# Three of eight output blocks of a gated layer finished by another engine, in another order

## The chip, the cores and the metric

The kernel runs on the 8 cores of one Trainium2 chip, each core with its own tokens and no exchange between cores. The metric is the device time in microseconds of the slowest core. The engines of a core are TensorE (PE in the rows), VectorE (DVE), ScalarE (ACT), GpSimd (POOL) and SyncE (SP); each runs its own instructions in order, and they meet by semaphores (`wait_ge` and `then_inc`). SP and ScalarE issue the transfers named here.

## The reference

For x of 2 x 8192 tokens x 1024, float32:

```
xn = layernorm(x)
s  = (layernorm-like normed retention(xn Wq, xn Wk, xn Wv) * sigmoid(xn Wg)) @ Wo + bo
h  = gelu(xn @ w1 + b1)                  # 1024 -> 4096
y  = h @ w2 + b2                         # 4096 -> 1024
out = x + s * silu(y)
```

Each core computes 2048 tokens of it. The attention part leaves s in a DRAM tensor `s_scr`. The kernel computes silu(y) as y * (1 + tanh(y/2)) / 2, with the half already in s.

## The kernel before

The feed-forward part takes the 2048 tokens in two groups (g = 0, 1) of 1024. Both matrix products are done with seven block products in place of eight (a Strassen-like scheme).

**First product.** For n = 16 g to 16 g + 15, in pairs, TensorE runs stage 1, 2 and 3 of n and n+1 (`stage1`, `stage2`, `stage3`). Stage 1 reads sums of weight blocks that VectorE makes (`w_comb(n)`, three sums, and `w_comb2(n)`, the two sums A6 and A7) and token blocks, which are also added beforehand (`x_comb(g, b)`, five of them, in the tile `xc`). The products of n lie in three of the eight PSUM banks `pF` (n even: 4, 5, 6; n odd: 7, 0, 1). Stage 2 of n waits for ScalarE's copy of one bank (`m5_copy`, L953), its second half for VectorE's first sum E (`ew`, L652, then W, L657). Stage 3 waits for ScalarE's Gelu (`hidden2`, L959).

**Second product.** `second(g)` runs seven products of 64 matmuls, with sums of hidden blocks from VectorE (`h_comb`). It leaves 16 output blocks of 128 x 512, f = 16 g to 16 g + 15. Blocks 0 to 7 of a group are final in banks after the third and fourth product; blocks 8 to 11 (C22, banks 4 to 7) after the sixth, blocks 12 to 15 (banks 0 to 3) one after the other in the seventh. For the last eight VectorE first adds a term kept in `wac` (`y_last`, L703) into one of two tiles `yb`. That sum is what frees the bank for the next group: stage 1 of n=16 waits for three such sums (block 10), that of n=17 for six (block 13).

**Finishing a block f.** It goes through four engines:

```
ACT   tanh_half(f)   th[f%2] = tanh(y/2)        waits g_fi >= f-1  (finish of f-2 over)
DVE   silu2(f)       th = (th + 1) * y          L710
POOL  finish(f)      th = th * s                L1134, signals g_mu
                     x  = th + x                L1137, signals g_fi
ACT   store_block(f) out block <- x             L990
```

ScalarE's queue has tanh of f, then the store of f-1, then tanh of f+1. SP loads s (`sf` tiles) and x (`xf` tiles) of a block (`load_block`, L447 and L450) into places that earlier blocks used: tiles of their own, parts of `xc`, and parts of the tokens `xnT`. Each load waits for the earlier user (`g_mu` for s, the store's landing `d_out` for x), and the loads of weights for the next stages (`load_slot`, L409) stand in the same queue.

**Order around the seam.** On VectorE, in the tail of group 0: tanh products of blocks 4 to 7 with the five `x_comb` of group 1 between them (the first waits for the stores of blocks 0 to 3), `w_comb(16)`, then sum 8, and for f = 9 to 14 sum f, product f-1, with `w_comb(17)`, `w_comb2(16)` and `w_comb2(17)` behind f = 9, 10 and 11; then sum 15 and products 14 and 15. ScalarE goes from tanh 15 to the copy for n=16, store 14, the copy for n=17, store 15, and the Gelus of n=16. In group 1 nothing follows; block 31 is done by `last_block` on VectorE in two halves of 256 columns (sum L723, times s L726, tanh product L729, plus x L732), with ScalarE's two tanh halves (L1026) between. The halves are stored by ScalarE (L1031) and SP (L472).

Of the kernel before, what the change touches and what calls it, by code (L numbers as in the profile page):

```python
# [10 lines left out]
ALU = mybir.AluOpType  # L11
# [20 lines left out]
def build_nc():  # L32
# [33 lines left out]
    def SEM(name):  # L66
        return st.enter_context(nc.semaphore(name))
# [245 lines left out]
    v_si = SEM("v_si")  # L313
    g_mu = SEM("g_mu")
    g_fi = SEM("g_fi")
    v_last = SEM("v_last")
    d_last = [SEM("d_last%d" % i) for i in range(2)]
    a_last = SEM("a_last")
# [27 lines left out]
    def splace(f):  # L346
        g, l = f // 16, f % 16
        p = l if l < 12 else l - 8
        return p, (2 * g + (1 if l < 12 else 2)) if 4 <= p <= 7 else g + 1

    def cplace(c):

# [5 lines left out]
    def sync_prog(e):  # L358
# [82 lines left out]
        def load_block(f):  # L441
            cc, ns = place(f)
            o = 1024 * cc + 512 * ns
            (px, kx), (pb, kb) = xplace(f), splace(f)
            if kb > 1:
                e.wait_ge(g_mu, f - 7 if f % 16 >= 12 else 16)
            e.dma_start(out=sf[pb][:, :], in_=s_scr[:, o:o + 512]).then_inc(d_sf[pb], 16)  # L447
            if kx > 1:
                e.wait_ge(d_out[px], 16 * (kx - 1))
            e.dma_start(out=xf[px][:, :], in_=xseg[:, o:o + 512]).then_inc(d_xf[px], 16)  # L450
# [17 lines left out]
                    load_block(f)  # L468
        for f in range(27, 32):
            load_block(f)  # L470
        e.wait_ge(v_last, 6)
        e.dma_start(out=out[128 * 11:128 * 12, 256:512],  # L472
                    in_=xf[xplace(31)[0]][:, 256:512]).then_inc(d_last[1], 16)
        for p in range(11):
            if p == xplace(31)[0]:
                e.wait_ge(d_out[p], 16 * (xplace(31)[1] - 1))
# [6 lines left out]
    def vector_prog(e):  # L483
# [222 lines left out]
        def silu2(f):  # L706
# [3 lines left out]
            e.scalar_tensor_tensor(th[f % 2][:, :], th[f % 2][:, :], 1.0, y[:, :],  # L710
                                   ALU.add, ALU.mult).then_inc(v_si, 1)

        def last_block():

            x, t, y, s = xf[xplace(31)[0]], th[1], yb[1], sf[splace(31)[0]]
# [72 lines left out]
        for g in range(2):  # L788
# [37 lines left out]
            for i in range(8):  # L826
                silu2(16 * g + i)
                if i in (5, 6):
                    h_comb(g, 13 + i)
                if g == 0 and i >= 4:  # L830
                    if i == 4:
                        e.wait_ge(g_mu, 4)
                        for p in range(4):
                            e.wait_ge(d_out[p], 16)
                    x_comb(1, i - 4)
            if g == 0:
                x_comb(1, B7)
                w_comb(16)
            y_last(16 * g + 8)
            for f in range(16 * g + 9, 16 * g + 15):  # L840
                y_last(f)
                silu2(f - 1)
                if f == 9:
                    w_comb(17)
                if f == 10:
                    w_comb2(16)
                if f == 11:
                    w_comb2(17)
            if g == 0:
                y_last(15)  # L850
                silu2(14)
                silu2(15)
            else:
                silu2(30)
                last_block()


    def scalar_prog(e):
# [116 lines left out]
        def tanh_half(f):  # L975
            i, k = f % 4, f % 16 // 4
            if k < 2:
                e.wait_ge(t_f, 28 * (f // 16) + (12, 16)[k] + i + 1)
                y = (pF[4 + i], pF[i])[k]
            else:  # L980
                e.wait_ge(v_fy, 8 * (f // 16) + 4 * (k - 2) + i + 1)
                y = yb[f % 2]
            if f >= 2:
                e.wait_ge(g_fi, f - 1)
            e.activation(th[f % 2][:, :], y[:, :], AF.Tanh, scale=0.5).then_inc(a_th, 1)  # L985

        def store_block(f):
            cc, ns = place(f)
            e.wait_ge(g_fi, f + 1)
            e.dma_start(out=out[128 * cc:128 * cc + 128, 512 * ns:512 * ns + 512],  # L990
                        in_=xf[xplace(f)[0]][:, :]).then_inc(d_out[xplace(f)[0]], 16)

        for g in range(2):
# [23 lines left out]
                e.copy(wac[:, 512 * i:512 * i + 512], pF[i][:, :]).then_inc(a_wc, 1)  # L1017
            for f in range(16 * g, 16 * g + 16 - g):
                tanh_half(f)
                if f > 16 * g and f != 15:  # L1020
                    store_block(f - 1)

        e.wait_ge(g_fi, 30)
        for h in range(2):
            e.wait_ge(v_fy, 16 + h)
            e.activation(th[1][:, 256 * h:256 * h + 256], yb[1][:, 256 * h:256 * h + 256],  # L1026
                         AF.Tanh, scale=0.5).then_inc(a_last, 1)
            if h == 0:
                store_block(30)
        e.wait_ge(v_last, 3)  # L1030
        e.dma_start(out=out[128 * 11:128 * 12, 0:256],  # L1031
                    in_=xf[xplace(31)[0]][:, 0:256]).then_inc(d_last[0], 16)


    def gpsimd_prog(e):
# [92 lines left out]
                    x_scale(c + 5)  # L1128

        def finish(f):  # L1130
            o = th[f % 2][:, :]
            e.wait_ge(d_sf[splace(f)[0]], 16 * splace(f)[1])
            e.wait_ge(v_si, f + 1)
            e.tensor_tensor(o, o, sf[splace(f)[0]][:, :], ALU.mult).then_inc(g_mu, 1)  # L1134
            e.wait_ge(*xload(f))
            e.wait_ge(g_mu, f + 1)
            e.tensor_tensor(xf[xplace(f)[0]][:, :], o, xf[xplace(f)[0]][:, :], ALU.add).then_inc(g_fi, 1)  # L1137

        r_scale(NC - 1)
        for f in range(31):  # L1140
            finish(f)


    def tensor_prog(e):
# [531 lines left out]
```

## Time and profile before

| | us |
|---|---|
| median of 3 runs (lowest to highest) | 890.18 (888.98 to 892.29) |
| the profiled execution, its own time | 888.43 |
| its span on the slowest core (core 7) | 886.9 |
| spans of the eight cores | 881.8 to 886.9 |
| TensorE busy | 827.0 (93%) |
| VectorE busy | 561.4 (63%) |
| ScalarE busy | 297.4 (34%) |
| GpSimd busy | 327.1 (37%) |

A span runs from the first to the last instruction that the profiler recorded on a core; the time of the execution is a little longer. Times in rows are microseconds from the start of the span, on core 7 unless a row group says otherwise. The granted clock of TensorE is 0.98 of full speed in the mean and lies at 0.7 in the slice of 22 us that holds the seam between the groups.

### The profile page before, as it was taken

How to read it: one execution, taken by the hardware profiler on the slowest of the kernel's cores; microseconds unless marked ns; L12 is line 12 of the kernel's file. 1: busy time of each engine (PE TensorE's matmuls, PEld its weight loads, DVE VectorE, ACT ScalarE, POOL GpSimd, SP SyncE). 2: the span in 40 equal slices, each digit the busy share in tenths (PEclk: the TensorE clock that was granted, in tenths of full speed). 3: DMA queues.
4: the chain of work that ended last, by engine and by line, in shares of the span. 5: the costliest groups of instructions: out<-in, count | busy, mean ns of one | idle time of the engine just before them, and what ended most of it. 6: DMA issues, size and time to landing. Idle time of an engine off the chain costs nothing.

```text
span 886.9 us, 15449 instructions; the slowest of 8 cores (881.8 to 886.9 us)
## 1 busy us (share of the span) xinstructions
PE 827.0 (93%) x5080; PEld 423.6 (48%) x5080; DVE 561.4 (63%) x863; ACT 297.4 (34%) x451; POOL 327.1 (37%) x455
## 2 busy tenths in 40 slices
PE   3998898999999999999988999999996999999994
PEld 1553464666655555556443444444442444444441
DVE  4845425777777766766887778642386778645144
ACT  2742122334333333333325465310112555510111
POOL 3431132766656677765500000000678000000467
PEclk9999999999999999999999999999997999999998
DMA  8999979566666767666542223497686333379574
GB/s 220 319 258 206 182 136 186 133 172 169 184 183 177 182 148 206 180 148 148 160 167 67 100 96 96 127 291 227 200 234 200 98 96 96 96 232 313 163 230 155
DMA packets 85485, 154.77 MB, mean 175 GB/s; under 512 B 5920, under 2 KB 51232, under 8 KB 84768
## 3 DMA queue, kind: packets, MB, share of 16 engines
q1 hardware_dynamic: 76896, 125.26, 47.3%
q0 software_dynamic: 3616, 19.67, 14.8%
q10 hardware_dynamic: 4896, 8.85, 2.6%
q8 instruction: 44, 0.72, 0.3%
q14 instruction: 33, 0.27, 0.1%
HBM read 141.97 MB, written 39.85 MB: 205 GB/s over the span
## 4 chain that ended last, share of the span: by engine, by line
PE 71%; DMA 12%; POOL 6%; DVE 5%; issue 5%; SPq 1%; ACT 0%; DVEq 0%; POOLq 0%; ACTq 0%
PE pF L1146 41%; PE pR L1146 24%; DMA xp<-xpre 4%; DMA btS<-btr 3%; DMA WvS<-Wv 2%; PE pM L1146 2%; DMA s_scr<-sst 2%; POOL th L1134 1%; PE pC L1146 1%; PE pS L1146 1%; DMA wr<-w1b 1%; DVE bnX L497 1%; POOL xf L1137 1%; PE pT L1325 1%; DVE Pm L577 1%
## 5 line engine op out<-in xcount | busy, mean ns | idle before, releaser
L1146 PE MATMUL pF<-wr,U 128*128 128x512 bf16 x640 | 138.8, 379 | 0.0
L1134 POOL TENSOR_TENSOR th<-th,xc 128x512 f32<-128x512 f32 x8 | 10.1, 1266 | 302.3 <-DVE th L710 302.3
L1146 PEld LDWEIGHTS pF<-wr,U 128*128 128x128 bf16 x640 | 62.7, 98 | 75.5
L1146 PE MATMUL pF<-xc,wc 128*128 128x512 bf16 x384 | 91.5, 381 | 0.1
L1146 PE MATMUL pF<-xnT,wc 128*128 128x512 bf16 x256 | 62.9, 390 | 6.9 <-DVE wac L667 2.7
L682 DVE TENSOR_TENSOR U<-hT 128x2048 bf16<-128x2048 bf16 x40 | 49.5, 1259 | 31.1 <-PE pF L1146 29.1
L1146 PE MATMUL pF<-xc,wr 128*128 128x512 bf16 x256 | 59.3, 386 | 6.0 <-ACT wac L953 6.0
L1146 PE MATMUL pM<-XH 128*128 128x512 bf16 (+3 forms) x288 | 48.9, 332 | 15.7 <-ACT XH L864 15.7
L1146 PE MATMUL pR<-WgS,xnT 128*128 128x512 bf16 x256 | 59.6, 386 | 3.0 <-DVE Vb L559 3.0
L1146 PE MATMUL pR<-xnT,WqS 128*128 128x256 bf16 x512 | 60.2, 277 | 0.0
L1146 PEld LDWEIGHTS pF<-xc,wc 128*128 128x128 bf16 x384 | 37.7, 98 | 46.5 <-issue 2.1
L1146 PE MATMUL pF<-wr,hT 128*128 128x512 bf16 x256 | 58.0, 380 | 0.0
L1146 PE MATMUL pR<-WkS,xnT 128*128 128x512 bf16 x256 | 57.9, 379 | 0.0
L1146 PE MATMUL pR<-WvS,xnT 128*128 128x512 bf16 x256 | 57.9, 379 | 0.0
L1146 PE MATMUL pR<-WoS,AT 128*128 128x512 bf16 x248 | 56.3, 380 | 0.0
L577 DVE SCALAR_TENSOR_TENSOR Pm<-pC,mask 128x512 bf16<-128x512 f32 x64 | 41.2, 686 | 23.7 <-PE pC L1146 23.4
L1146 PEld LDWEIGHTS pR<-xnT,WqS 128*128 128x128 bf16 x512 | 49.8, 100 | 8.0
L985 ACT ACTIVATE th<-pF 128x512 f32<-128x512 f32 x16 | 9.6, 597 | 121.2 <-PE pF L1146 96.1
L930 ACT COPY KT<-pT 128x1024 bf16<-128x1024 bf16 x16 | 16.2, 1012 | 93.7 <-PE pT L1359 93.7
L1146 PEld LDWEIGHTS pM<-XH 128*128 128x128 bf16 x288 | 26.3, 99 | 37.9 <-issue 19.1
L1146 PEld LDWEIGHTS pF<-xnT,wc 128*128 128x128 bf16 x256 | 25.4, 100 | 39.0 <-issue 11.0
L1146 PEld LDWEIGHTS pF<-xc,wr 128*128 128x128 bf16 x256 | 25.3, 99 | 37.3 <-issue 8.4
(162 smaller groups left out, 1438.7 us busy)
## 6 DMA issues: line engine op xcount, KB each, us to landing
wr<-w2b SPq DMA_DIRECT2D x56, 512.0 KB, 4.5
pl<-w SPq DMA_DIRECT2D x32, 512.0 KB, 9.2
wr<-w1b SPq DMA_DIRECT2D x32, 512.0 KB, 4.4
w2b<-po SPq DMA_DIRECT2D x32, 448.0 KB, 8.5
xp<-xpre SPq DMA_DIRECT2D x24, 512.0 KB, 13.0
w1b<-w POOLq DMA_DIRECT2D x16, 512.0 KB, 8.9
s_scr<-sst SPq DMA_DIRECT2D x15, 512.0 KB, 10.6
xs<-xseg SPq DMA_DIRECT2D x14, 512.0 KB, 13.8
```

Source lines behind the costliest of these rows:

```text
L497: e.bn_stats(bnX[:, k + 6 * h:k + 6 * h + 6], xs[p][:, 512 * h:512 * h + 512]).then_inc(v_xb, 1)
L577: e.scalar_tensor_tensor(Pm4[:, 4 * ab:4 * ab + 4, hh, :], pC[hh][:, :].rearrange("p (q n) -> p q n", n=128), float(D ** (-128 * c)), mask ...
L682: e.tensor_tensor(U[su % 6][:, :].rearrange("p (k t) -> p k t", t=512), p, r, op).then_inc(v_u, 1)
L930: e.copy(KT[:, :], pT[:, :]).then_inc(a_kt, 1)
L985: e.activation(th[f % 2][:, :], y[:, :], AF.Tanh, scale=0.5).then_inc(a_th, 1)
L1134: e.tensor_tensor(o, o, sf[splace(f)[0]][:, :], ALU.mult).then_inc(g_mu, 1)
L1137: e.tensor_tensor(xf[xplace(f)[0]][:, :], o, xf[xplace(f)[0]][:, :], ALU.add).then_inc(g_fi, 1)
L1146: return e.matmul(o, l, r, start=start, stop=stop, skip_group_check=True, **kw)
L1325: i = e.transpose(bank[:, 128 * k:128 * k + 128], Ab[:, 128 * k:128 * k + 128], ident[:, :])
```

## The change

Blocks 9, 11 and 15 of group 0, and 9 and 11 of group 1 (25 and 27), are finished by VectorE: `take_s` multiplies the sum in `yb` by s, in s's tile; `finish` of VectorE makes (th + 1) times that, again in s's tile, and adds it to x. (Block 31 is done by `last_block`, as before.) GpSimd finishes the others, and its product goes into s's tile too and no longer into `th`. So the tanh of block f waits only until `th` of f-2 has been read (`taken`), and the place of s is free only when the block is done (`done`). ScalarE stores block f-2 behind tanh f. The `x_comb` of group 1 wait for two stores each, or for what they overwrite, and not for all four at once. `w_comb(16)` moves behind blocks 8 and 9, `w_comb(17)`, `w_comb2(16)` and `w_comb2(17)` behind sums 12, 13 and 14. At the end SP stores block 30 and ScalarE both halves of block 31.

```diff
@@ -347,6 +348,21 @@
         g, l = f // 16, f % 16
         p = l if l < 12 else l - 8
         return p, (2 * g + (1 if l < 12 else 2)) if 4 <= p <= 7 else g + 1
+
+    def by_vector(f):
+
+        return f % 16 in (9, 11, 15)
+
+    def nth(f):
+
+        return sum(by_vector(j) == by_vector(f) for j in range(f + 1))
+
+    def taken(f):
+
+        return (v_si, f + 1) if by_vector(f) else (g_mu, nth(f))
+
+    def done(f):
+        return (v_fi, 2 * nth(f)) if by_vector(f) else (g_fi, nth(f))
 
     def cplace(c):
 
@@ -442,8 +458,10 @@
             cc, ns = place(f)
             o = 1024 * cc + 512 * ns
             (px, kx), (pb, kb) = xplace(f), splace(f)
-            if kb > 1:
-                e.wait_ge(g_mu, f - 7 if f % 16 >= 12 else 16)
+            if f % 16 >= 12:
+                e.wait_ge(*done(f - 8))
+            elif f >= 16:
+                e.wait_ge(*done(pb + 8 if 4 <= pb <= 7 else pb))
             e.dma_start(out=sf[pb][:, :], in_=s_scr[:, o:o + 512]).then_inc(d_sf[pb], 16)
             if kx > 1:
                 e.wait_ge(d_out[px], 16 * (kx - 1))
@@ -468,9 +486,9 @@
                     load_block(f)
         for f in range(27, 32):
             load_block(f)
-        e.wait_ge(v_last, 6)
-        e.dma_start(out=out[128 * 11:128 * 12, 256:512],
-                    in_=xf[xplace(31)[0]][:, 256:512]).then_inc(d_last[1], 16)
+        e.wait_ge(*done(30))
+        e.dma_start(out=out[128 * 10:128 * 11, 0:512],
+                    in_=xf[xplace(30)[0]][:, :]).then_inc(d_out[xplace(30)[0]], 16)
         for p in range(11):
             if p == xplace(31)[0]:
                 e.wait_ge(d_out[p], 16 * (xplace(31)[1] - 1))
@@ -709,6 +727,22 @@
             e.wait_ge(a_th, f + 1)
             e.scalar_tensor_tensor(th[f % 2][:, :], th[f % 2][:, :], 1.0, y[:, :],
                                    ALU.add, ALU.mult).then_inc(v_si, 1)
+
+        def take_s(f):
+
+            s = sf[splace(f)[0]][:, :]
+            e.wait_ge(d_sf[splace(f)[0]], 16 * splace(f)[1])
+            e.wait_ge(v_fy, 8 * (f // 16) + f % 16 - 7)
+            e.tensor_tensor(s, yb[f % 2][:, :], s, ALU.mult).then_inc(v_fi, 1)
+
+        def finish(f):
+            s, x = sf[splace(f)[0]][:, :], xf[xplace(f)[0]][:, :]
+            e.wait_ge(a_th, f + 1)
+            e.wait_ge(v_fi, 2 * nth(f) - 1)
+            e.scalar_tensor_tensor(s, th[f % 2][:, :], 1.0, s, ALU.add, ALU.mult).then_inc(v_si, 1)
+            e.wait_ge(*xload(f))
+            e.wait_ge(v_si, f + 1)
+            e.tensor_tensor(x, s, x, ALU.add).then_inc(v_fi, 1)
 
         def last_block():
 
@@ -828,30 +862,40 @@
                 if i in (5, 6):
                     h_comb(g, 13 + i)
                 if g == 0 and i >= 4:
-                    if i == 4:
-                        e.wait_ge(g_mu, 4)
-                        for p in range(4):
-                            e.wait_ge(d_out[p], 16)
+
+                    if i < 6:
+                        e.wait_ge(d_out[2 * i - 8], 16)
+                        e.wait_ge(d_out[2 * i - 7], 16)
+                    else:
+                        e.wait_ge(*done(2 * i - 11))
                     x_comb(1, i - 4)
             if g == 0:
                 x_comb(1, B7)
-                w_comb(16)
-            y_last(16 * g + 8)
-            for f in range(16 * g + 9, 16 * g + 15):
+            for f in (16 * g + 8, 16 * g + 10):
                 y_last(f)
-                silu2(f - 1)
-                if f == 9:
-                    w_comb(17)
-                if f == 10:
-                    w_comb2(16)
-                if f == 11:
-                    w_comb2(17)
+                y_last(f + 1)
+                take_s(f + 1)
+                silu2(f)
+                finish(f + 1)
+                if f == 8:
+                    w_comb(16)
+            y_last(16 * g + 12)
+            if g == 0:
+                w_comb(17)
+            silu2(16 * g + 12)
+            y_last(16 * g + 13)
+            if g == 0:
+                w_comb2(16)
+            silu2(16 * g + 13)
+            y_last(16 * g + 14)
+            if g == 0:
+                w_comb2(17)
+            silu2(16 * g + 14)
             if g == 0:
                 y_last(15)
-                silu2(14)
-                silu2(15)
+                take_s(15)
+                finish(15)
             else:
-                silu2(30)
                 last_block()
 
 
@@ -981,12 +1025,12 @@
                 e.wait_ge(v_fy, 8 * (f // 16) + 4 * (k - 2) + i + 1)
                 y = yb[f % 2]
             if f >= 2:
-                e.wait_ge(g_fi, f - 1)
+                e.wait_ge(*taken(f - 2))
             e.activation(th[f % 2][:, :], y[:, :], AF.Tanh, scale=0.5).then_inc(a_th, 1)
 
         def store_block(f):
             cc, ns = place(f)
-            e.wait_ge(g_fi, f + 1)
+            e.wait_ge(*done(f))
             e.dma_start(out=out[128 * cc:128 * cc + 128, 512 * ns:512 * ns + 512],
                         in_=xf[xplace(f)[0]][:, :]).then_inc(d_out[xplace(f)[0]], 16)
 
@@ -1017,19 +1061,19 @@
                 e.copy(wac[:, 512 * i:512 * i + 512], pF[i][:, :]).then_inc(a_wc, 1)
             for f in range(16 * g, 16 * g + 16 - g):
                 tanh_half(f)
-                if f > 16 * g and f != 15:
-                    store_block(f - 1)
-
-        e.wait_ge(g_fi, 30)
+                if f >= 16 * g + 2:
+                    store_block(f - 2)
+        store_block(29)
+
+        e.wait_ge(*taken(29))
         for h in range(2):
             e.wait_ge(v_fy, 16 + h)
             e.activation(th[1][:, 256 * h:256 * h + 256], yb[1][:, 256 * h:256 * h + 256],
                          AF.Tanh, scale=0.5).then_inc(a_last, 1)
-            if h == 0:
-                store_block(30)
-        e.wait_ge(v_last, 3)
-        e.dma_start(out=out[128 * 11:128 * 12, 0:256],
-                    in_=xf[xplace(31)[0]][:, 0:256]).then_inc(d_last[0], 16)
+        for h in range(2):
+            e.wait_ge(v_last, 3 * h + 3)
+            e.dma_start(out=out[128 * 11:128 * 12, 256 * h:256 * h + 256],
+                        in_=xf[xplace(31)[0]][:, 256 * h:256 * h + 256]).then_inc(d_last[h], 16)
 
 
     def gpsimd_prog(e):
@@ -1128,17 +1172,18 @@
                     x_scale(c + 5)
 
         def finish(f):
-            o = th[f % 2][:, :]
+            s, x = sf[splace(f)[0]][:, :], xf[xplace(f)[0]][:, :]
             e.wait_ge(d_sf[splace(f)[0]], 16 * splace(f)[1])
             e.wait_ge(v_si, f + 1)
-            e.tensor_tensor(o, o, sf[splace(f)[0]][:, :], ALU.mult).then_inc(g_mu, 1)
+            e.tensor_tensor(s, th[f % 2][:, :], s, ALU.mult).then_inc(g_mu, 1)
             e.wait_ge(*xload(f))
-            e.wait_ge(g_mu, f + 1)
-            e.tensor_tensor(xf[xplace(f)[0]][:, :], o, xf[xplace(f)[0]][:, :], ALU.add).then_inc(g_fi, 1)
+            e.wait_ge(g_mu, nth(f))
+            e.tensor_tensor(x, s, x, ALU.add).then_inc(g_fi, 1)
 
         r_scale(NC - 1)
-        for f in range(31):
-            finish(f)
+        for f in range(32):
+            if not by_vector(f):
+                finish(f)
 
 
     def tensor_prog(e):
```

## Rows read from the trace of the kernel before

**Rows 1.** The page, part 1: busy us, share of the span, instructions.
```profile
PE 827.0 (93%) x5080; PEld 423.6 (48%) x5080; DVE 561.4 (63%) x863; ACT 297.4 (34%) x451; POOL 327.1 (37%) x455
```

**Rows 2.** Timeline of TensorE at the seam: start, duration, idle before and releaser.
```profile
665.66 1.89 PE L1146 MATMUL pF<-xnT,wc 128*128 128x512 bf16 x8
...
671.06 3.41 PE L1146 MATMUL pF<-xnT,wc 128*128 128x512 bf16 x8 [2.64 <-DVE yb L703]
...
681.37 5.10 PE L1146 MATMUL pF<-xc,wr 128*128 128x512 bf16 x16 [6.04 <-ACT wac L953]
686.55 3.61 PE L1146 MATMUL pF<-xc,wc 128*128 128x512 bf16 x16
```

**Rows 3.** The same timeline of core 5.
```profile
676.74 6.42 PE L1146 MATMUL pF<-xc,wr 128*128 128x512 bf16 x16 [7.57 <-ACT wac L953]
```

**Rows 4.** Timeline of all engines, blocks 12 to 15 of the seam.
```profile
674.51 0.69 DVE L710 SCALAR_TENSOR_TENSOR th<-th,yb 128x512 f32<-128x512 f32 x1 [1.64 <-ACT th L985]
674.58 1.75 POOL L1137 TENSOR_TENSOR xf<-th,xf 128x512 f32<-128x512 f32 x1
...
676.41 0.34 ACTq L990 DMA_DIRECT2D out<-xf  x1
676.90 0.63 ACT L985 ACTIVATE th<-yb 128x512 f32<-128x512 f32 x1 [2.49 <-POOL xf L1137]
...
680.02 0.63 ACT L985 ACTIVATE th<-yb 128x512 f32<-128x512 f32 x1 [2.49 <-POOL xf L1137]
680.55 0.57 ACT L953 COPY wac<-pF 128x512 f32<-128x512 f32 x1
```

**Rows 5.** The same timeline once stage 2 of n=16 runs.
```profile
681.36 0.68 DVE L652 TENSOR_TENSOR wac<-pF,wac 128x512 f32<-128x512 f32 x1
...
685.28 0.34 ACTq L990 DMA_DIRECT2D out<-xnT  x1
...
685.72 0.69 ACT L959 ACTIVATE hT<-pF,cstS 128x512 bf16<-128x512 f32 x1 [2.00 <-PE pF L1146]
```

**Rows 6.** The same timeline: VectorE and GpSimd side by side.
```profile
660.19 1.26 POOL L1137 TENSOR_TENSOR xnT<-th,xnT 128x512 f32<-128x512 f32 x1
660.25 1.48 DVE L639 TENSOR_TENSOR wc<-wr 128x512 bf16<-128x512 bf16 x1
...
664.87 1.27 POOL L1137 TENSOR_TENSOR xnT<-th,xnT 128x512 f32<-128x512 f32 x1
...
665.53 1.16 DVE L710 SCALAR_TENSOR_TENSOR th<-th,yb 128x512 f32<-128x512 f32 x1
```

**Rows 7.** The same timeline, x combinations to the first sums.
```profile
650.13 3.90 DVE L627 TENSOR_TENSOR xc<-xnT 128x2048 bf16<-128x2048 bf16 x2
...
653.09 2.07 POOL L1137 TENSOR_TENSOR xnT<-th,xnT 128x512 f32<-128x512 f32 x1
...
655.37 0.43 DVE L638 TENSOR_TENSOR wc<-wr 128x512 bf16<-128x512 bf16 x1 [1.34 <-DMA wr<-w1b]
...
656.38 1.28 DVE L703 TENSOR_TENSOR yb<-wac,pF 128x512 f32<-128x512 f32 x2
```

**Rows 8.** The same timeline: a store's issue and the load that waited for it.
```profile
650.82 0.34 ACTq L990 DMA_DIRECT2D out<-xf  x1
...
658.64 0.33 SPq L450 DMA_DIRECT2D xf<-xseg  x1
```

**Rows 9.** Timeline of VectorE and SP at the end.
```profile
858.70 0.69 DVE L703 TENSOR_TENSOR yb<-wac,pF 128x512 f32<-128x512 f32 x1 [2.30 <-PE pF L1146]
...
877.86 0.69 DVE L710 SCALAR_TENSOR_TENSOR th<-th,yb 128x512 f32<-128x512 f32 x1 [2.42 <-ACT th L985]
...
881.47 1.30 DVE L732 TENSOR_TENSOR xnT<-xnT,th 128x256 f32<-128x256 f32 x1
...
882.69 0.41 DVE L723 TENSOR_TENSOR yb<-wac,pF 128x256 f32<-128x256 f32 x1
...
884.81 0.34 SPq L472 DMA_DIRECT2D out<-xnT  x1
```

More of the change, by code:

```diff
@@ L315, in build_nc @@
     g_fi = SEM("g_fi")
+    v_fi = SEM("v_fi")
     v_last = SEM("v_last")
```

## The prediction

> **What bounds the kernel now.** I read the page first. TensorE is busy for 93% of the span [rows 1], so only the places where TensorE waits, and what follows its last product, can move the time. The change touches two. One is the seam between the two token groups, where eight output blocks are finished while the next group's first products want their banks and ScalarE. The other is the end, after the last product.
>
> The timeline of TensorE gives the seam [rows 2]. The last product of group 0 ends at 665.66 us. The first half of the next pair, stage 1 of n=16, runs at once. Stage 1 of n=17 waits 2.64 us for VectorE's sum of block 13, and stage 2 of n=16 waits a further 6.04 us for ScalarE's copy. Stage 2 then takes 5.10 us for 16 matmuls, since the granted clock is at its half level (0.427 us a matmul against 0.216); it ends at 686.47. On another core the same 16 take 6.42 us [rows 3].
>
> Who is late there is seen in the timeline of the other engines [rows 4]. GpSimd's add of one block takes 1.75 us, since VectorE's tanh product runs beside it; with the multiplication (1.27 us) and the hops a block takes 3.12 us. ScalarE's next tanh waits for the add, because the product still lies in th. So eight blocks pass at GpSimd's pace, and the tanh of block 15 starts only at 680.02; the copy stands right behind it.
>
> The timeline once stage 2 runs [rows 5] shows two more holders: VectorE's first sum E at 681.36, and the store of block 15, which holds ScalarE until 685.28, so that the first Gelu ends at 686.41 and stage 3 starts at 686.55.
>
> At the end the same 3.12 us pace sets VectorE's tanh product of block 30 (877.86), and the last half block's add waits a GpSimd operation out (1.30 us) [rows 9].
>
> **Prices, all from rows.** VectorE's operation on 128x512 f32 takes 0.69 us and lets the next begin after 0.64 [rows 7]. The rows show that an operation of VectorE with both inputs in SBUF and one of GpSimd don't run together. VectorE's tanh product that waits ends 0.55 us after GpSimd's (665.53+1.16 against 664.87+1.27), a bf16 sum 0.28 us after (660.25+1.48 against 660.19+1.26) [rows 6]. GpSimd's add that waited ends 1.13 us after VectorE's operation (674.58+1.75 against 674.51+0.69) [rows 4]. They take turns: GpSimd slipped in between two bf16 sums of VectorE that follow each other directly [rows 6]. A tanh is 0.63 us, ScalarE's issue of a store 0.34 [rows 4], a hop between engines about 0.1 (the gaps between these rows).
>
> **Change, part 1: three of eight blocks by VectorE.** Removed from GpSimd at the seam are six operations, 3 x 2 x 1.13 = 6.8 us of the shared time. VectorE gains take_s and the add, six operations of 0.55 to 0.69 us; its tanh product only changes its partner from y to s. The trace has no 128x512 take_s or add on VectorE; the nearest rows are the halves of the last block (1.30 us when it waited) and the full tanh product. The lower end is 0.55, the upper 0.69 alone; where it waits I use GpSimd's end + 0.55. The shared time falls by 3 x (2.26 - 1.10) = 3.5 us a group. That isn't the gain, since the order of VectorE's queue counts.
>
> The Trainium skill has a rule against this edit: in Perfetto Trace Analysis, Optimizing Scalar/DVE Operations, it says of the two engines that share the read port that "offloading operations between those two might not help". By the rule the sum would be nought; by the rows' turns it is what follows, and the rule is a rival below.
>
> **Part 2: product in s's place, and tanh released by it.** Tanh of f now waits for the multiplication of f-2 and not for the add. That takes one add (1.13 to 1.75 us) off the cycle. In exchange the stores of f-2 stand behind tanh f.
>
> **Part 3: the order.** The weight sums of n=16 go behind blocks 8 and 9. The sum of block 8 then starts when the x combinations end, at 654.03, and not at 656.38 [rows 7]; the sums' transfer, which cost a wait of 1.34 us, has long landed. The five x combinations themselves start up to 2.2 us earlier, but h_comb between them still waits for TensorE's product, and they share turns with GpSimd. Replayed with the prices above I get their end at 654.03 again, so I take nothing for it.
>
> **The seam, step by step** (ends, us): sums 8 and 9 655.36, take_s 9 656.16, tanh product 8 656.75, product 9 657.4, GpSimd mult 8 658.5, VectorE add 9 659.1, GpSimd add 8 660.2. Then weight sums 16 661.2, sums 10 and 11 662.45, take_s 663.2, products 10 and 11 664.5, mult 10 665.6, add 11 666.2, sum 12 beside add 10 (667.3), weight sums 17 668.3, product 12 668.9, sum 13 669.5. Stage 1 of n=17 can start at 669.65 instead of 671.06. Then mult 12 670.3, the two sums A6 and A7 of n=16 with GpSimd's add between them 671.95, product 13 672.6, sum 14 673.3, mult 13 674.1, the two sums of n=17, again with an add between, 675.75, product 14 676.4, sum 15 677.05, tanh 15 677.8, store 13 678.2, copy 678.8. Stage 2 starts at 679.05, 2.3 us earlier than 681.37.
>
> Not all of it stays. Behind sum 15 VectorE now has take_s, product and add of block 15 ahead of E of n=16. They take turns with mult 14 (677.8) and add 14 (679.5), so add 15 ends at about 680.9 and E at 681.6. The first four matmuls of stage 2 at half clock are over at 680.75; the next four wait for E until 681.75, which costs 1.0 us. The store of block 15 holds ScalarE only until about 681.3, so the first Gelu is no longer what stage 3 waits for. With the same half clock over the restart stage 3 starts 2.3 - 1.0 = 1.3 us earlier. Bounds of the seam: nothing, if two further turns are lost (2 x 1.13 is more than 1.3), and 3.6 us if no turn falls between the two pairs of bf16 sums (2 x 1.13 more). I take 1.3, where the turns fall as in [rows 6].
>
> **The end.** Sum 24 starts at 858.70 [rows 9]. By the same turns: product 26 866.65, product 27 867.3, mult 26 868.4, add 27 869.0, add 26 870.1. Product 28 then ends at 871.1, mult 28 872.4, product 29 873.2, add 28 874.3, mult 29 875.7, product 30 876.25 (before 878.55). Add 29 ends at 877.4, the first half's take_s 877.7, mult 30 878.8, its product 879.1, add 30 880.2, its add 880.5. The second half's sum starts at 880.45 instead of 882.69 and goes on as in the rows. The last store is issued at 882.5 instead of 884.81; that is 2.3 us. ScalarE issues it instead of SP, and SP stores block 30, both free by then. Bounds: 1.0 us, if one of the last turns is lost (1.26), and 3.5, if one more is won.
>
> **Moved transfers.** Store 6 moves from 650.82 behind tanh 8, to 655.5. SP's load of x for block 13 waited for that store to land at 658.64, 7.8 us after its issue [rows 8]; it would now go at 663.3 at the latest. Behind it in SP's queue are x and s of 14 and 15 and the w1 loads from 664.79 on, which come about 1.5 us later. The longest landing here is about 7.8 us, so x of 13 is there by 671.1; add 13 needs it at 674.3. Cover 3 us; without it the seam loses what it exceeds. The weights of n=18 are summed after 683. I count nought.
>
> **Sum.** 1.3 + 2.3 = 3.6 us. The profiled execution took 888.43 us (its span 886.9), so 884.8 for it. It lies 1.75 us under the median of the runs, 890.18; from that median the forecast is 886.6 us (-0.4%).
>
> **Rivals.** (A) As worked out: 886.6, own range 885.7 to 888. Chance 0.50. (B) More comes: VectorE wins the turns in its pairs of sums (2.3 us), or the shorter pauses spare stage 2 its half clock (5.10 us against 16 x 0.216 = 3.5 us, 1.6 us). That gives 884.3 to 885.0. For it: one core's and another's stage 2 differ by 1.3 us [rows 2, 3]. Against: TensorE's pause before stage 2 is 6.6 us in my steps, longer than the 6.04 after which the clock was at half. Chance 0.25. (C) Nothing comes, as the two engines only exchange turns: each of VectorE's three extra operations a block waits a full GpSimd operation (1.26) and the 3.12 us pace stays: 889 to 890.2. The rule quoted above would give this. For it: 1.30 us for a half-block add in rows 9. Against: with three blocks moved GpSimd stands idle before products 10 and 12, and shared time falls 3.5 us. Chance 0.17. (D) Slower: VectorE, now first in both chains, loses a mult and an add (2.5 us) instead of one operation at each of its added operations. Six at the seam and four at the end would give 10 x 1.26 = 12.6 us, so 899.2 if all do; it decides by more than 0.5% once seven of the ten do (8.8 us against 3.6 + 4.45). Against: no row shows VectorE waiting two operations out. Chance 0.08.
>
> **From these to the numbers.** What a measurement of this kernel can tell from no change is about 0.5%, 4.45 us. Faster by more (under 885.7) is B and the near end of A: 0.29. Slower by more is D: 0.08. The rest, 0.63, is no difference. The range reaches from B's 883.5, where both its gains come in part, to C's 890.6.
>
> **What would show it.** Stage 1 of n=17 waits about 1.2 us for VectorE; stage 2 of n=16 starts some 13.4 us after the last product of group 0 (before 15.7) and has a wait of about 1 us for E inside; tanh 15 waits for VectorE's sum, no longer for GpSimd's add; the last store is issued 24 us after sum 24 starts (before 26.1); VectorE's new 128x512 operations last 0.7 alone and up to 1.8 waiting. Wrong it would be if TensorE waits elsewhere, if x of block 13 or 14 comes late, or if VectorE's E of n=16 comes after 683.

## The result and the profile after

| | median us | runs | ratio to before, beside it |
|---|---|---|---|
| before | 891.12 | 7 | |
| after | 887.07 | 7 | 0.9951, 95% interval 0.9929 to 0.9973 |
| before, second time | 890.84 | 17 | |
| after, second time | 886.61 | 12 | 0.9950, 95% interval 0.9932 to 0.9968 |

The change makes the kernel 0.5% faster, 4.4 us of 891 (2.4 to 6.3 by the first interval), small, but clear of no change in both measurements. The forecast was 3.6 us. One execution of the changed kernel in each measurement (993.83 us in the first) and one of the kernel before in the second ran with one die of the chip at a lower granted clock; the medians count them, the ratios do not.

The page after, slowest core (core 6): busy time, share of the span, instructions.

```profile
span 885.2 us, 15363 instructions; the slowest of 8 cores (877.2 to 885.2 us)
...
PE 822.2 (93%) x4988; PEld 423.5 (48%) x5080; DVE 571.8 (65%) x873; ACT 297.5 (34%) x451; POOL 311.0 (35%) x445
```

VectorE has taken up 10 us and GpSimd has given up 16. The spans of the cores say little here: on core 6 the span is 885.2 us, against 885.3 before, though both places of the change became shorter on it. The first matmul of the next group comes at 666.64 us on this core after, and between 660.1 and 666.6 on the eight; before, between 661.2 and 665.7. That spread arises ahead of the change and hides it. So I measure three lengths that start inside the place of the change, on all eight cores, and take the mean:

- **restart**: from the first matmul of group 1 (stage 1 of n=16) to that of stage 2 of n=16
- **stage 3**: from the same point to the first matmul of stage 3 of n=16
- **end**: from the start of VectorE's sum of block 24 to the end of the last store's issue

| us | n=17's stage 1 | restart | stage 3 | end |
|---|---|---|---|---|
| before | 5.23 | 15.57 | 21.09 | 26.44 |
| after | 3.28 | 12.09 | 19.52 | 23.94 |
| after, second time | 3.27 | 12.08 | 19.61 | 24.08 |

The seam is 1.57 us shorter and the end 2.50, together 4.07; the runs say 4.4. All eight cores have the same restart and end after the change within 0.05 us (the second time the end is 0.3 longer on three cores). Their stage 3 lies between 19.14 and 20.31, and the kernel before has a restart between 15.10 and 16.36. After, TensorE's timeline at the seam (core 6), which answers to [rows 2]:

```profile
666.64 1.89 PE L1191 MATMUL pF<-xnT,wc 128*128 128x512 bf16 x8
...
669.94 1.89 PE L1191 MATMUL pF<-xnT,wc 128*128 128x512 bf16 x8 [0.54 <-DVE yb L721]
...
678.75 1.86 PE L1191 MATMUL pF<-xc,wr 128*128 128x512 bf16 x4 [6.06 <-ACT wac L997]
681.88 5.28 PE L1191 MATMUL pF<-xc,wr 128*128 128x512 bf16 x12 [1.26 <-DVE wac L670]
686.95 4.07 PE L1191 MATMUL pF<-xc,wc 128*128 128x512 bf16 x16
```

Stage 1 of n=17 waits 0.54 us for VectorE and no longer 2.64. Stage 2 starts 12.11 us after 666.64 (15.71 before), but now in two parts: four matmuls, a wait of 1.26 us for VectorE's E (L670), then twelve, which take 5.28 us where 12 x 0.216 = 2.6 would be full clock. Core 6 has the longest; on the other seven the twelve take 4.11 to 4.67 us. Before, sixteen took 5.10 on core 7.

Blocks 8 and 9 on VectorE and GpSimd, answering to [rows 6, 7]:

```profile
654.60 1.27 DVE L721 TENSOR_TENSOR yb<-wac,pF 128x512 f32<-128x512 f32 x2
...
657.19 0.68 DVE L742 SCALAR_TENSOR_TENSOR xnT<-th,xnT 128x512 f32<-128x512 f32 x1
657.42 1.58 POOL L1178 TENSOR_TENSOR xnT<-th,xnT 128x512 f32<-128x512 f32 x1 [1.61 <-DVE th L728]
657.98 1.57 DVE L745 TENSOR_TENSOR xnT<-xnT 128x512 f32<-128x512 f32 x1
659.14 1.53 POOL L1181 TENSOR_TENSOR xnT<-xnT 128x512 f32<-128x512 f32 x1
659.47 1.49 DVE L656 TENSOR_TENSOR wc<-wr 128x512 bf16<-128x512 bf16 x1
```

The order is the one that was replayed: product 9 (657.19), mult 8 held up by it (657.42, 1.58 us), VectorE's add 9 held up by mult 8 (657.98, 1.57 us), add 8 held up by that (1.53 us), the first weight sum held up in turn (1.49 us). A VectorE operation of 0.69 us takes 1.57 there. The Trainium skill states in SBUF — State Buffer, Who interferes with whom, that the port pair which these two engines share is an exclusive lock, and that a VectorE instruction with two SBUF inputs contends with a GpSimd instruction that reads SBUF. These rows agree with it.

Block 15 and the restart, answering to [rows 4, 5]:

```profile
673.42 1.18 DVE L663 TENSOR_TENSOR wc<-wr 128x512 bf16<-128x512 bf16 x1
674.46 1.26 POOL L1181 TENSOR_TENSOR xf<-sf,xf 128x512 f32<-128x512 f32 x1
674.52 1.48 DVE L664 TENSOR_TENSOR wc<-wr 128x512 bf16<-128x512 bf16 x1
...
676.52 0.67 DVE L721 TENSOR_TENSOR yb<-wac,pF 128x512 f32<-128x512 f32 x1
676.75 1.27 POOL L1178 TENSOR_TENSOR sf<-th,sf 128x512 f32<-128x512 f32 x1 [1.03 <-DVE th L728]
677.30 1.26 DVE L736 TENSOR_TENSOR sf<-yb,sf 128x512 f32<-128x512 f32 x1
677.35 0.63 ACT L1029 ACTIVATE th<-yb 128x512 f32<-128x512 f32 x1 [3.08 <-DVE yb L721]
677.42 0.34 ACTq L1034 DMA_DIRECT2D out<-xf  x1
677.91 0.58 ACT L997 COPY wac<-pF 128x512 f32<-128x512 f32 x1
...
678.66 1.56 DVE L742 SCALAR_TENSOR_TENSOR sf<-th,sf 128x512 f32<-128x512 f32 x1
...
680.33 0.69 DVE L745 TENSOR_TENSOR xnT<-sf,xnT 128x512 f32<-128x512 f32 x1
680.94 0.68 DVE L670 TENSOR_TENSOR wac<-pF,wac 128x512 f32<-128x512 f32 x1
681.10 0.34 ACTq L1034 DMA_DIRECT2D out<-xnT  x1
681.54 0.69 ACT L1003 ACTIVATE hT<-pF,cstS 128x512 bf16<-128x512 f32 x1 [0.71 <-DVE xnT L745]
```

The first three rows are the two weight sums of n=17 in the middle of this stretch, with a GpSimd add between them. Tanh 15 waits for VectorE's sum (676.52) and not for GpSimd's add. The copy (L997) follows at 677.91. Then VectorE still makes take_s, the product (678.66, 1.56 us, it waited for GpSimd) and the add (680.33) of block 15, and E comes only at 680.94. The Gelu at 681.54 no longer holds stage 3: it is over 4.7 us before stage 3 starts.

The end, answering to [rows 9]:

```profile
859.54 0.69 DVE L721 TENSOR_TENSOR yb<-wac,pF 128x512 f32<-128x512 f32 x1 [2.03 <-PE pF L1191]
...
875.47 1.42 DVE L728 SCALAR_TENSOR_TENSOR th<-th,yb 128x512 f32<-128x512 f32 x1 [0.88 <-ACT th L1029]
...
881.60 1.89 ACTq L1075 DMA_DIRECT2D out<-xnT  x2
...
882.64 0.42 DVE L766 TENSOR_TENSOR xnT<-xnT,th 128x256 f32<-128x256 f32 x1
```

The same add of the last half in the kernel before (core 7, to be counted from 858.70):

```profile
884.31 0.42 DVE L732 TENSOR_TENSOR xnT<-xnT,th 128x256 f32<-128x256 f32 x1
```

Product 30 ends 17.35 us after sum 24 starts (875.47 + 1.42 - 859.54), before 19.85. The last half's add starts after 23.10 instead of 25.61, and the last store's issue ends after 23.95 (881.60 + 1.89 - 859.54; the row holds both halves' issues) instead of 26.45.

### The profile page after: what moved, and what is told of

Its sections match the earlier page's. It is cut to its first block, busy times and chain, and to the rows that moved or that the text cites. A ratio compares the mean times of both kernels' runs of the same rounds, so it can differ in the third digit from the quotient of the medians.

```text
span 885.2 us, 15363 instructions; the slowest of 8 cores (877.2 to 885.2 us)
## 1 busy us (share of the span) xinstructions
PE 822.2 (93%) x4988; PEld 423.5 (48%) x5080; DVE 571.8 (65%) x873; ACT 297.5 (34%) x451; POOL 311.0 (35%) x445
## 3 DMA queue, kind: packets, MB, share of 16 engines
q0 software_dynamic: 3616, 19.67, 14.6%
## 4 chain that ended last, share of the span: by engine, by line
PE 73%; DMA 11%; DVE 7%; issue 5%; POOL 2%; SPq 1%; ACT 0%; DVEq 0%; ACTq 0%; POOLq 0%
PE pF L1191 39%; PE pR L1191 27%; DMA xp<-xpre 4%; DMA btS<-btr 3%; PE pM L1191 3%; DMA WvS<-Wv 2%; DMA s_scr<-sst 1%; PE pC L1191 1%; PE pS L1191 1%; DVE yb L721 1%; DVE xc L645 1%; PE pT L1404 1%; PE pT L1370 1%; PE pT L1265 1%; DVE bnP L505 1%
## 5 line engine op out<-in xcount | busy, mean ns | idle before, releaser
L1178 POOL TENSOR_TENSOR xc<-th,xc 128x512 f32<-128x512 f32 x8 | 10.1, 1262 | 307.0 <-DVE th L728 307.0
L1191 PE MATMUL pF<-xc,wr 128*128 128x512 bf16 x252 | 61.2, 395 | 7.5 <-ACT wac L997 6.1
L1191 PE MATMUL pF<-xnT,wc 128*128 128x512 bf16 x251 | 60.0, 379 | 5.2 <-DVE wac L685 2.7
L1191 PE MATMUL pR<-WgS,xnT 128*128 128x512 bf16 x240 | 57.0, 379 | 0.8
L1191 PE MATMUL pR<-WoS,AT 128*128 128x512 bf16 x235 | 53.3, 379 | 2.1 <-issue 2.1
L572 DVE TENSOR_TENSOR Kb<-pR,bkB 128x512 bf16<-128x512 f32 x32 | 22.0, 687 | 31.7 <-PE pR L1191 31.6
```

What stands on the lines that cost most here:

```text
L572: e.tensor_tensor(Kb[:, 512 * u:512 * u + 512], pR[u][:, :], bkB[:, 512 * u:512 * u + 512], ALU.add).then_inc(v_k, 1)
L1178: e.tensor_tensor(s, th[f % 2][:, :], s, ALU.mult).then_inc(g_mu, 1)
L1191: return e.matmul(o, l, r, start=start, stop=stop, skip_group_check=True, **kw)
```

## The experiments

Lengths are means over the eight cores of the profiled execution. "Sum" is what stage 3 and end together gained over before; "time" what the ratio says of 891 us, with its 95% interval as a ratio.

| kernel | n=17 | restart | stage 3 | end | sum | time | ratio |
|---|---|---|---|---|---|---|---|
| p2_alone | 4.42 | 14.15 | 19.82 | 26.18 | 1.5 | 1.6 | 0.9982 (0.9964 to 1.0000) |
| p3_alone | 3.06 | 14.61 | 19.92 | 26.46 | 1.2 | 1.3 | 0.9985 (0.9971 to 0.9999) |
| p23_no_moved_blocks | 2.59 | 13.54 | 19.36 | 26.17 | 2.0 | 2.2 | 0.9975 (0.9959 to 0.9991) |
| p12_old_order | 7.27 | 14.16 | 22.14 | 23.95 | 1.4 | 1.3 | 0.9985 (0.9972 to 0.9997) |
| seam_by_gpsimd | 2.59 | 13.55 | 19.38 | 24.33 | 3.8 | 5.1 | 0.9943 (0.9924 to 0.9962) |
| e_ahead | 3.27 | 12.09 | 17.33 | 23.95 | 6.3 | 5.6 | 0.9937 (0.9915 to 0.9959) |
| clock_kept | 3.28 | 12.13 | 18.63 | 23.95 | 5.0 | 5.6 | 0.9937 (0.9915 to 0.9958) |
| e_ahead_clock_kept | 3.28 | 12.13 | 16.70 | 23.95 | 6.9 | 7.4 | 0.9917 (0.9900 to 0.9935) |
| best | 3.28 | 12.11 | 15.56 | 24.08 | 7.9 | 6.8 | 0.9924 (0.9899 to 0.9949) |

The ratios of seam_by_gpsimd and e_ahead rest on four executions each, the others on five to twelve. The intervals reach 1.1 to 2.2 us to either side and can't part neighbours. The lengths can part more, though each comes from one execution. On the eight cores of one kernel restart and end lie within 0.4 us, except for p3_alone's restart (14.38 to 14.91). Stage 3 spreads by up to 1.7 us where stage 2 runs in part at the half clock. The expectations of the first four kernels below count the end to the start of the last issue, 0.34 us less than this table.

**Parts 2 and 3 alone, together, and part 3 undone.** By the edits:

```diff
 # p2_alone: the changed kernel, VectorE's order as before, and
-        return f % 16 in (9, 11, 15)
+        return f == 31
```
```diff
 # p3_alone: the kernel before, VectorE's tail
-                w_comb(16)
             y_last(16 * g + 8)
             for f in range(16 * g + 9, 16 * g + 15):
                 y_last(f)
+                if f == 12: w_comb(17)
+                if f == 13: w_comb2(16)
+                if f == 14: w_comb2(17)
                 silu2(f - 1)
+                if f == 10: w_comb(16)
```
```diff
 # p23_no_moved_blocks: the changed kernel with p3_alone's tail and
-        return f % 16 in (9, 11, 15)
+        return f == 31
```
```diff
 # p12_old_order: the changed kernel, weight sums moved
+            if g == 0: w_comb(16)          # ahead of sum 8
...
-                if f == 8: w_comb(16)
+                if f == 8: w_comb(17)      # behind blocks 8, 9
+                if f == 10: w_comb2(16); w_comb2(17)
```

> Part 2 alone (product in s's place, tanh released by it, stores of f-2), all blocks by GpSimd, old order of the weight sums. Measured by three lengths: stage 2 of n=16 after the first matmul of the next group (before 15.6 us, after 12.1, means of the cores), stage 3 (21.1 and 19.5), last store's issue after sum 24 (26.1 and 23.6). Theory Q (turns on the shared port and the order in each queue): tanh 15 no longer waits for add 13, so stage 2 at 13.9; but GpSimd's pace of 3.1 us a block stays, store 15 and the first Gelu come as late as before, so stage 3 at 20.5 to 21; end 25 to 26; time -0.5 to -1.5 us. Rival P (only the relief of GpSimd by the moved blocks counts): all three lengths as before the change, time unchanged.

> Part 3 alone: the kernel before with the weight sums of n=16 behind block 9 and those of n=17 spread behind sums 12 to 14. Theory Q: the chain of blocks starts 2.3 us earlier and keeps GpSimd's pace, so stage 2 at 13.3 to 14, stage 3 at 19 to 20, end 26.1 unchanged; time -1.5 to -2 us. Rival P: order of VectorE counts for nothing while GpSimd sets the pace: 15.6, 21.1, 26.1, time unchanged.

> The changed kernel with part 1 undone: all blocks by GpSimd, both other parts kept. Theory Q: both gains of the single parts add at the seam: stage 2 at 12 to 12.5, stage 3 at 19 to 19.5 (store 15 is late by GpSimd's pace), end 25 to 26; time about 1.5 us over the changed kernel, mostly at the end. Rival P: the three lengths go back to 15.6, 21.1 and 26.1, the whole gain of 4.4 us is lost.

> The changed kernel with part 3 undone: the weight sums of n=16 ahead of sum 8 and those of n=17 behind blocks 9 and 11. Theory Q: the chain starts 2.3 us later, stage 2 at 13.5 to 14.5, stage 3 at 20.5 to 21, end 23.6 as in the changed kernel; time 1 to 1.5 us over it. Rival P: as the changed kernel in all three lengths.

Theory P falls: without any moved block the restart is still 2.0 us earlier and stage 3 1.7 us. Theory Q holds in its directions, not in all its sizes. p2_alone brought stage 3 to 19.8 where I wrote 20.5 at the least. p3_alone left the restart at 14.6 where 14 was the most. p23's restart is 13.5, not 12 to 12.5: the two parts' gains at the restart (1.4 and 1.0) give 2.0 together. There GpSimd's pace is the limit: ScalarE's copy stands behind the store of block 13, which waits for GpSimd's add. p12 is worse than I expected at stage 3, 22.14, later than before the change, and by the ratios 3.0 us slower than the changed kernel where I wrote 1 to 1.5. Its chain of blocks starts 2.1 us later (sum 8 comes 9.97 us ahead of the first matmul on core 0, not 12.04), and the four sums A6 and A7 of n=16 and n=17, 2.4 us, stand ahead of sum 12. So stage 1 of n=17 starts only at 7.27.

TensorE in p23_no_moved_blocks (core 0), the row to set beside the changed kernel's:

```profile
665.87 1.89 PE L1184 MATMUL pF<-xnT,wc 128*128 128x512 bf16 x8
...
668.46 1.89 PE L1184 MATMUL pF<-xnT,wc 128*128 128x512 bf16 x8
...
679.41 5.96 PE L1184 MATMUL pF<-xc,wr 128*128 128x512 bf16 x16 [8.19 <-ACT wac L990]
```

Stage 2 starts 13.54 us after the first matmul and runs its sixteen matmuls in one piece; stage 3 follows 19.34 after it, 0.2 us sooner than the mean of the changed kernel, whose restart is 1.45 us ahead. The cores of the two kernels overlap there (19.21 to 19.61 and 19.14 to 20.31). So at the seam, in this order of the queues, the three moved blocks were worth nothing that these lengths can show. At the end the two moved there (25 and 27; block 31 was on VectorE already) are worth 2.2 us (26.17 against 23.94).

**Only the end by VectorE.** In group 0 all blocks by GpSimd in p23's order, in group 1 as changed:

```diff
-        return f % 16 in (9, 11, 15)
+        return f in (25, 27, 31)
```

> The changed kernel with VectorE finishing blocks only in group 1 (25 and 27); in group 0 GpSimd finishes all sixteen. Lengths as before: stage 2 and stage 3 of n=16 after the first matmul of the next group, and the last store's issue after sum 24. Theory S (the moved blocks are worth nothing at the seam, since what they give at the restart is lost in the wait for E, and 2.2 us at the end): 13.5, 19.4 and 23.9; time as the changed kernel within 0.5 us. Rival P (the moved blocks pay at the seam): stage 3 at 20.5 or later, time over 1 us longer.

Theory S holds at the seam, 13.55 and 19.38, and the ratio is that of the changed kernel or better. The end, 24.33, is 0.4 us over the forecast: product 28 starts 0.37 us later after sum 24 than in the changed kernel, and no row shows what it waits for. What limits the seam is another queue. ScalarE and TensorE (core 5):

```profile
678.40 0.59 ACT L1018 COPY wac<-pF 128x512 f32<-128x512 f32 x1 [1.51 <-POOL xf L1202]
...
683.62 0.34 ACTq L1055 DMA_DIRECT2D out<-xnT  x1
...
684.06 0.69 ACT L1024 ACTIVATE hT<-pF,cstS 128x512 bf16<-128x512 f32 x1 [1.99 <-POOL xnT L1202]
...
684.89 3.61 PE L1212 MATMUL pF<-xc,wc 128*128 128x512 bf16 x16
```

The copy (678.40) comes 1.4 us later than in the changed kernel, counted from the first matmul. Store 15 waits for GpSimd's add until 683.62; the Gelu behind it ends at 684.75, and stage 3 starts at 684.89, as before the change. On five cores stage 3 comes at 19.2 by this Gelu. On the other three (19.6 to 19.75) stage 2 itself takes longer, 6.2 to 6.4 us, at the half clock.

**E of n=16 ahead of block 15's product and add.**

```diff
                 take_s(15)
+                ew_e(16)        # the first sum of ew(16)
                 finish(15)
```

> The changed kernel with VectorE's sum E of n=16 ahead of the product and the add of block 15. Theory E (stage 2's second half waits 1.26 us for E, because block 15 stands ahead of it in VectorE's queue): that wait goes, stage 2 still at 12.1, stage 3 at 18.3 (19.5 less 1.3), time 1.2 us less than the changed kernel. Rival: the add of block 15 and the store on ScalarE that waits for it come later and the Gelu of n=16 becomes the limit, or W of n=16 and E of n=17 do: stage 3 stays at 19.2 to 19.6.

```profile
677.09 5.30 PE L1197 MATMUL pF<-xc,wr 128*128 128x512 bf16 x16 [6.06 <-ACT wac L1003]
682.22 3.62 PE L1197 MATMUL pF<-xc,wc 128*128 128x512 bf16 x16
```

These rows are of core 2. The wait in stage 2 is gone, and stage 3 comes 2.2 us earlier (17.33), not 1.2. The wait cost more than its length. In the changed kernel the time from restart to stage 3 is 7.43 us. The pause takes 1.4 of it (four matmuls at half clock are through 1.7 us after the restart, the fifth starts at 3.13), which leaves 6.0 for sixteen matmuls, here 5.24. Half clock costs 0.211 us a matmul (0.427 less 0.216), so by this estimate some 4 matmuls more ran at half because the pause lay among them.

**TensorE kept busy through its wait.**

```diff
+            if n == 17:
+                for _ in range(7):
+                    for k in range(4):
+                        mm(pRr[:, :], wcomb(n, A1)(k), xcomb(B1)(k), k == 0, k == 3)
             product(pRr, wcomb(n, A1), xcomb(B1), True, True, t_s1)
```

> The changed kernel, in which TensorE makes the last product of stage 1 of n=17 seven times more (28 matmuls, the same result again), so that it is busy during its wait for ScalarE's copy. Theory H (stage 2 is long because the clock is granted at half after the wait): the granted clock stays full, the twelve matmuls behind E take 2.7 us in place of 4.2 to 5.3, stage 3 at 17.9 (19.5 less 1.6), the wait for E grows to 2.1 us; time 1.5 us less. Rival W (VectorE's sums, E of n=17 above all, are what stage 2 waits for, and the clock only fills that time): stage 3 at 19 to 19.5, no difference.

Half held. TensorE on core 2:

```profile
671.12 7.07 PE L1191 MATMUL pF<-xc,wc 128*128 128x512 bf16 x31
678.21 1.02 PE L1191 MATMUL pF<-xc,wr 128*128 128x512 bf16 x4
681.35 2.75 PE L1191 MATMUL pF<-xc,wr 128*128 128x512 bf16 x12 [2.12 <-DVE wac L670]
683.94 3.62 PE L1191 MATMUL pF<-xc,wc 128*128 128x512 bf16 x15
```

The twelve matmuls behind E take 2.75 us, stage 3 at 17.84. On cores 0, 1, 5 and 7 they took 4.3 and stage 3 came at 19.4 to 19.5. There the granted clock fell after the pause for E, now 2.0 to 2.1 us, though it had been full up to the pause; on the other four it stayed full after the same pause. The view by windows of core 0 shows it (the column behind the busy times is the granted clock):

```profile
678.00:680.00 2.00, 1.97 (x11) 0.72 (x8) 1.79 (x3) 1.15 (x2) 1.86 (x2) 1.00 1.03 412
680.00:682.00 2.00, 0.81 (x4) 0.19 (x2) 1.90 (x3) 0.58 (x1) 0.72 (x1) 1.00 0.64 247
682.00:684.00 2.00, 1.09 (x3) 0.44 (x4) 1.83 (x4) 0.69 (x1) 0.00 (x0) 0.67 0.54 202
684.00:686.00 2.00, 2.00 (x6) 0.75 (x5) 1.83 (x6) 0.69 (x1) 0.00 (x0) 0.50 0.11 18
```

The clock is full through the first four matmuls of stage 2; behind the pause it is at its half level until 686. Two things are on the path: the pause and the clock.

**Both, and what comes next.** The first kernel has both edits. The second also puts E of n=17 ahead of block 15, ScalarE's copy for n=17 ahead of store 14, and store 15 behind the Gelus:

```diff
                 take_s(15)
                 ew_e(16)
+                ew_e(17)
                 finish(15)
```
```diff
 # ScalarE, n = 16
                 m5_copy(n)
-                store_block(14)
                 m5_copy(n + 1)
-                store_block(15)
+                store_block(14)
                 hidden2(n)
                 hidden2(n + 1)
+                store_block(15)
```

> Both edits together. Theory: if E's wait and the half clock are both on the path, stage 3 comes at 12.1 + 3.5 + what E of n=17 still costs (1 us) = 16.6, 2.9 us ahead of the changed kernel, and the kernel is the fastest of all, some 7 us under the kernel before. Rival W: E of n=17 (VectorE) or the Gelu behind store 15 (ScalarE) is next and holds stage 3 at 17.5 to 18.3, so that the two edits together give little more than one.

> The changed kernel with E of n=16 and of n=17 both ahead of the product and add of block 15, ScalarE's copy for n=17 ahead of store 14, store 15 behind the Gelus of n=16 and n=17, and TensorE's 28 repeated matmuls. Theory: what still held stage 3 at 16.7 us was ScalarE's copy behind store 14 (0.46 us) and E of n=17 behind add 15 (0.37 us); without them stage 2 takes its 3.5 us and stage 3 starts at 15.6 to 15.8; time 1 us less, 8 us under the kernel before, ratio 0.991. Rival: the Gelus or W of n=16 hold stage 3 or the next pair, and the 1 us is lost again by the start of stage 1 of n=18 (3.5 us behind stage 3 in the changed kernel).

TensorE of e_ahead_clock_kept (core 2), then of best (core 4):

```profile
679.49 1.89 PE L1197 MATMUL pF<-xc,wr 128*128 128x512 bf16 x8
681.83 1.02 PE L1197 MATMUL pF<-xc,wr 128*128 128x512 bf16 x4 [0.46 <-ACT wac L1003]
683.23 1.02 PE L1197 MATMUL pF<-xc,wr 128*128 128x512 bf16 x4 [0.37 <-DVE wac L669]
```

```profile
669.28 7.07 PE L1198 MATMUL pF<-xc,wc 128*128 128x512 bf16 x32
676.39 3.61 PE L1198 MATMUL pF<-xc,wr 128*128 128x512 bf16 x16
679.84 3.62 PE L1198 MATMUL pF<-xc,wc 128*128 128x512 bf16 x16
683.78 1.89 PE L1198 MATMUL pF<-xnT,wc 128*128 128x512 bf16 x8 [0.32 <-DVE wac L690]
```

The first: full clock on all cores and two short waits, for the copy behind store 14 (0.46) and for E of n=17 (0.37); stage 3 at 16.70, as expected. In the second both are gone, sixteen matmuls in 3.61 us, stage 3 at 15.56 on every core within 0.1. But stage 1 of n=18 now waits 0.32 us for a later sum of VectorE (L690). VectorE works almost without a gap from the add of block 15 through both W and the six weight sums of the next pair to these sums. Counted to the start of stage 1 of n=18 (20.15 and 19.50) the second kernel keeps 0.65 of its 1.14 us. Both are clearly faster than the kernel before: 0.9917 and 0.9924. The runs can't part the two. Measured together, the last one's median is 884.6 and the changed kernel's 886.6; their intervals overlap.

The last runs repeated the changed kernel beside it:

> The changed kernel once more, beside the next one on the same chip. From the lengths of the seam (1.6 us shorter) and of the end (2.5 us) every theory expects 4.1 us under the kernel before, a ratio of 0.9954.

It gave 0.9950 and lengths within 0.15 us of the first time.

## Why the prediction was right, and which steps missed

- **The sum.** 3.6 us forecast, 4.1 by the lengths, 4.4 by the runs. The range and its likeliest case (A) hold; the medians after lie at 886.6 and 887.1.
- **The end.** 2.3 us forecast, 2.50 measured. The turns replayed well: product 26 ends 7.83 us after sum 24 starts (forecast 7.95), product 30 after 17.35 (forecast 17.55).
- **The restart.** Forecast 13.4, measured 12.1: this term was mis-sized by 1.3 us. Sum 8 started 12.04 us ahead of the group's last product's end, not 11.63, so the earlier x combinations gave 0.4 where I took nothing. I put ScalarE's store 13 in line between tanh 15 and the copy, 0.45 us; the rows at 677.35, 677.42 and 677.91 show its issue beside the tanh. From tanh 15 to the copy are 0.56 us, and 0.53 in [rows 4] with no store between. The rest, some 0.5 us, are turns a little shorter than replayed.
- **Stage 1 of n=17.** 1.2 us of waiting forecast, 0.54 measured.
- **What the restart loses again.** I charged 1.0 us for E behind block 15; the idle row is 1.26, 1.4 from start to start, and the loss is 1.9 us (7.43 against 5.52 from restart to stage 3). The step that failed is "with the same half clock over the restart": beyond the pause some 0.5 us were lost at half clock, and e_ahead shows that the pause makes more matmuls run at half. The two misses, 1.2 us too little gained at the restart and 0.9 too little lost behind it, have opposite signs. That the seam came to 1.57 where 1.3 was forecast is in good part luck.
- **Part 1's worth.** The prediction never said what each part brings. It put the shared time freed at 3.5 us a group and said that this isn't the gain. The experiments say that the gain of it at the seam was nought. In group 1 the 3.5 was miscounted, as only two blocks move there (2.3 us); the sum did not use it. That moving them did not pay at the seam (19.36 without, 19.52 with) and did at the end (26.17 and 23.94) goes with VectorE's queue: at the end nothing that TensorE needs stood behind the moved blocks, at the seam E did. The Trainium skill's rule in Perfetto Trace Analysis, Optimizing Scalar/DVE Operations, is that moving work between these two engines might not help. The seam agrees with it and the end does not.
- **Transfers.** Store 6 and the load of x of block 13:

```profile
655.49 0.34 ACTq L1034 DMA_DIRECT2D out<-xf  x1
...
660.84 0.33 SPq L468 DMA_DIRECT2D xf<-xseg  x1
```

The load went 5.35 us after the store and not 7.8, and no operation on block 13 waited for it. Counting nought was right.

- **Rivals.** (B) did not come by itself: its two mechanisms were not in the changed kernel, where a turn fell between the pairs of sums (1.18 and 1.48 us, the rows from 673.42 on) and the clock was at half. That the clock is worth something is shown by clock_kept and its pair. (C) and (D) are out: VectorE's longest new operation is 1.58 us on any core, one turn and not two.

Open: seam_by_gpsimd's time is 1.3 us better than its lengths, inside its interval. Whether the later gains need the blocks moved at the seam was not run. An estimate from the rows: seam_by_gpsimd's restart at 13.55 and sixteen matmuls at full clock (3.45) put stage 3 at 17.0 at the earliest, against 15.56 for best. So the moved blocks may well be worth something at the seam once the pause and the half clock are gone. And the spread of 660 to 667 us at which the cores reach the seam, larger than all effects here, was not studied.

## What to carry to other kernels

When two engines take turns, replay the turns instruction by instruction; the sum of freed time alone did not tell the gain here (3.5 us freed at the seam, nought gained). Before moving work to another engine look at what stands behind it in that engine's queue: at the seam the moved block delayed the sum that TensorE waits for next, and putting that sum ahead gave the 2.2 us that the moved blocks did not give there. The wait inside stage 2 cost its length and half clock on matmuls behind it (1.3 us of waiting, 2.2 us gained when it went), so look at a short pause behind a long one too.

## What the runs showed of the hardware

- A pause of 2.1 us, after TensorE had worked at full clock, brought the granted clock to half on four of eight cores and not on the other four, in the same execution.
- The issue of a store stood in ScalarE's queue behind a tanh and began 0.07 us after the tanh's start (677.42 and 677.35). When its semaphore had long come, it cost the next operation next to nothing (0.56 us from tanh to copy, 0.53 without a store).
- Repeating a product with the same result, 28 matmuls in the wait, kept the clock full up to the restart on all eight cores (the first four matmuls of stage 2 take 1.02 us, not 1.86), and the restart came no later than by 0.04 us (12.13 against 12.09).
